# Head attention from split halves on four row tiles, a fourth stage slot, and a new order of the steps

## What was changed

Three parts. (1) The stage has four slots instead of three. (2) The head stage keeps queries and context as bf16 halves in their own 32 rows and makes each score of three matmuls on the 32-row tile of its head; it works in four parts (row tile and column half), with the layout of the attention stages: four banks of transposed scores, maxima added by a matmul of ones, and one bank of sums that ScalarE copies out. The placement, the stacking DMAs and the constant rows go. (3) All lists of steps up to the head stage are in a new order, and conversions change their place and engine. In the attention stages the step `rows` has one wait more; their division reads the bank of the sums as before.

```diff
-SLOTS = 3
+SLOTS = 4
 attn0 DVE
-Y0 Y1 T0 T1 L000 P00 L010 P01 P10 P11 S00 .. M0 P02 P12 S10 .. M1 L041 L051 S20 S21 S22 S23 M2
-P03 P13 Q0 L061 S30 S31 S32 S33 M3 L070 L071 C0 Q1 C1 L081 Q2 C2 Q3 C3 A0 N0 A1 N1
+Y0 Y1 T0 T1 L000 P00 L010 P01 P10 P11 S00 .. M0 P02 P12 S10 .. M1 P03 P13 S20 S21 S22 S23 M2 S30
+S31 S32 S33 M3 Q0 C0 Q1 C1 Q2 C2 Q3 C3 A0 N0 A1 N1
 attn0 ACT
+T0 T1 L000 L010 P00 L011 P01 P10 L020 L001 P11 c0 P02 P12 R0 L030 E00 c1 E01 L021 L031 P03 E02 P13 R1 E03 L050 E10
+E11 E12 L040 L051 V0 V1 E13 L060 L041 R2 E20 E21 E22 E23 C0 R3 E30 C1 E31 E32 E33 L080 C2 C3 L090 L081
 feature ACT
-y0 y1 L090 L100 L110 e0 e1 e2 e3
+L061 L100 y0 y1 e0 e1 e2 L070 e3 L101 L091 L071
 mlp PE
-H H k0 k1 H k2 T0 T1 H g00 ..
+H T0 T1 g00 ..
 mlp ACT
-T0 T1 f00 f01 L120 q0 L121 .. a2 L141 a3 O0 O1 L150 L151 L160 L161
+L110 T0 T1 L111 f00 L120 f01 q0 L130 .. L140 .. a3 L141 O0 O1
 attn1 ACT
-T0 T1 P00 P10 P01 P11 R0 ..
+L150 L121 T0 T1 L151 P00 P10 P01 L131 P11 R0 E00 R1 L160 P12 V0 P02 L161 V1 ..
 head PE
+H H k0 k1 s00 s01 s02 s03 s10 r0 s11 t00 s12 s13 t01 s20 n00 r1 s21 t10 s22 n01 s23 t11 n10 s30 r2 t20 s31 n11 s32
+t21 s33 n20 r3 t30 n21 t31 n30 n31
 head_tensor
-        nc.tensor.matmul(h.A[n % 3][:, :], m.q_stack_y[0:96, r, u, tile * P:(tile + 1) * P],
-                         m.k_context[0:96, r, u, :], start=True, stop=True).then_inc(s.ha_full, 1)
+    def scores(v, n):                       # two heads of one pair, 32 rows each
+        for k, (a, b) in enumerate(((0, 0), (0, 1), (1, 0))):
+            for j in range(2):
+                ...
+                ins = nc.tensor.matmul(h.A[(at + j) % 3][:, :], y[a][r, u, rows_m], c[b][r, u, :], start=(k == 0),
+                                       stop=(k == 2))
+    def scores_t(v, kk):
+        pe.wait_ge(s.h_qmax, v + 1)
+        if v or kk:
+            pe.wait_ge(s.h_exp, 8 * v + 4 * kk)
+        for j in range(2):
+            at, k = slice(j * S, (j + 1) * S), 2 * kk + j
+            for n, (a, b) in enumerate(((0, 0), (0, 1), (1, 0))):
+                for r in range(G):
+                    nc.tensor.matmul(h.B[r][:, at], c[a][heads[r], u, k * P:(k + 1) * P], y[b][heads[r], u, cols], ...)
+        ...                                 # then ones16 x negrow into the same banks
+    def sums(v, kk):                        # numerators and denominators, one bank
+        ...
 head_scalar
+    def take_sums(v):
+        act.wait_ge(s.h_sums, 2 * v + 2)
+        nc.scalar.copy(h.taken[:, v % 2, :], h.sums[:, :]).then_inc(s.h_taken, 1)
 head_vector
+    def quotient(part):
+        nc.vector.reciprocal(h.rden, h.taken[:, part % 2, S:2 * S]).then_inc(s.h_rden, 1)
+        nc.vector.tensor_tensor(h.quot, h.taken[:, part % 2, 0:S], h.rden, ALU.mult).then_inc(s.h_quot, 1)
+        ins = nc.vector.tensor_tensor(m.x[:, u, cols], m.x[:, u, cols], h.quot, ALU.add)
```

More of the change, by code:

```diff
@@ L102 @@
         "PE": """
-T0 T1 H H H P00 P01 P10 P11 S0 B0 P02 P12 R0 S1 M0 V0 R1 B1 M1 V1 S2 W0 P03 P13 R2 B2 M2 S3 W1 R3 B3 M3 W2 O0 O1
-W3 O2 O3
+T0 T1 H P00 P01 P10 H P11 B0 S0 P02 P12 R0 M0 S1 P03 P13 R1 S2 B1 M1 V0 V1 S3 B2 W0 R2 M2 R3 W1 B3 M3 W2 O0 W3 O1 O2
+O3
 """.split(),
         "ACT": """
-T0 T1 L000 P00 L010 P01 L001 P10 P11 L011 L020 P02 L021 P12 R0 E00 E01 E02 E03 L030 V0 R1 E10 E11 E12 E13 L031 V1
-L040 P03 P13 c0 R2 E20 E21 E22 E23 L050 C0 c1 R3 E30 E31 E32 E33 C1 L060 L080 C2 C3
+T0 T1 L000 L010 P00 L011 P01 P10 L020 L001 P11 c0 P02 P12 R0 L030 E00 c1 E01 L021 L031 P03 E02 P13 R1 E03 L050 E10
+E11 E12 L040 L051 V0 V1 E13 L060 L041 R2 E20 E21 E22 E23 C0 R3 E30 C1 E31 E32 E33 L080 C2 C3 L090 L081
 """.split(),
         "DVE": """
-Y0 Y1 T0 T1 L000 P00 L010 P01 P10 P11 S00 S01 S02 S03 M0 P02 P12 S10 S11 S12 S13 M1 L041 L051 S20 S21 S22 S23 M2
-P03 P13 Q0 L061 S30 S31 S32 S33 M3 L070 L071 C0 Q1 C1 L081 Q2 C2 Q3 C3 A0 N0 A1 N1
+Y0 Y1 T0 T1 L000 P00 L010 P01 P10 P11 S00 S01 S02 S03 M0 P02 P12 S10 S11 S12 S13 M1 P03 P13 S20 S21 S22 S23 M2 S30
+S31 S32 S33 M3 Q0 C0 Q1 C1 Q2 C2 Q3 C3 A0 N0 A1 N1
 """.split(),
@@ L127 @@
         "PE": """
-H H k0 k1 H k2 T0 T1 H g00 g01 g10 g11 g20 g21 g30 g31 o0 o1 o2 o3
+H T0 T1 g00 g01 g10 g11 g20 g21 g30 g31 o0 o1 o2 o3
 """.split(),
         "ACT": """
-T0 T1 f00 f01 L120 q0 L121 f10 f11 q1 h0 f20 f21 q2 h1 L130 f30 f31 q3 a0 L131 h2 a1 h3 L140 a2 L141 a3 O0 O1 L150
-L151 L160 L161
+L110 T0 T1 L111 f00 L120 f01 q0 L130 f10 f11 q1 h0 f20 L140 f21 q2 f30 h1 q3 a0 h2 a1 f31 h3 a2 a3 L141 O0 O1
 """.split(),
         "DVE": """
-Y0 Y1 f00 f01 L120 f10 L121 p00 p01 f11 p02 p03 f20 p10 t00 p11 f21 p12 t01 p13 p20 f30 p21 f31 t10 p22 t02 p30 t11 p23 t12
+Y0 Y1 f00 f01 f10 p00 p01 f11 p02 p03 f20 p10 t00 p11 f21 p12 t01 p13 p20 f30 p21 f31 t10 p22 t02 p30 t11 p23 t12
 p31 p32 t20 p33 t21 t22 t30 t31 t32 A0 N0 A1 N1
@@ L140 @@
         "PE": """
-H H k0 k1 H k2 T0 T1 H P00 P10 P01 S0 B0 P11 R0 S1 M0 V0 R1 B1 M1 P02 V1 P12 S2 W0 R2 B2 M2 P03 P13 S3 W1 R3 B3
-M3 O0 W2 O1 W3 O2 O3
+H H T0 T1 k0 k1 H P00 P10 P01 S0 B0 P11 R0 S1 M0 P02 P12 R1 V0 V1 S2 P03 W0 B1 R2 M1 P13 S3 B2 M2 W1 R3 B3 M3 W2 W3
+O0 O1 O2 O3
 """.split(),
         "ACT": """
-T0 T1 P00 P10 P01 P11 R0 E00 E01 E02 E03 V0 R1 E10 E11 E12 E13 P02 V1 P12 R2 E20 E21 E22 E23 C0 P03 P13 R3 C1 E30
-E31 E32 E33 C2 C3 L180
+L150 L121 T0 T1 L151 P00 P10 P01 L131 P11 R0 E00 R1 L160 P12 V0 P02 L161 V1 E01 E02 E03 P03 E10 E11 R2 P13 E12
+E13 E20 E21 E22 C0 E23 R3 E30 E31 E32 C1 E33 C2 C3
 """.split(),
         "DVE": """
-Y0 Y1 T0 T1 P00 P10 P01 S00 S01 S02 S03 M0 P11 S10 S11 S12 S13 M1 P02 P12 S20 S21 S22 S23 M2 Q0 C0 P03 P13 S30 S31
-S32 S33 M3 Q1 C1 w Q2 C2 Q3 C3 A0 N0 A1 N1
+Y0 Y1 T0 T1 P00 P10 P01 S00 S01 S02 S03 M0 P11 S10 S11 S12 S13 M1 P02 P12 S20 S21 S22 S23 M2 Q0 P03 P13 S30 S31 S32
+S33 M3 C0 Q1 C1 w Q2 C2 Q3 C3 A0 N0 A1 N1
 """.split(),
@@ L188 @@
         "Pool": """
-I M K N0 y0 L001 L011 L020 L021 L030 L031 B0 C0 Z S C1 N1 N2 N3 y3 L130 L131 L140 L141 L150 L151 B1 L160 L161 N4 y4
-L180 L181 L170 L171 N5 G L270 L271 L280 L281
+I M K N0 L011 L001 L020 L021 y0 C0 L031 C1 B0 L030 S N1 N2 L120 L141 L130 N3 y3 L140 L121 L131 L160 L151 B1 L150
+L161 N4 L190 y4 L180 L181 L170 L171 N5 G L270 L271 L280 L281
 """.split(),
@@ L371, in __init__ @@
         self.h_exp = sem("h_exp")
-        self.h_den = sem("h_den")
-        self.h_num = sem("h_num")
+        self.h_sums = sem("h_sums")
+        self.h_taken = sem("h_taken")
         self.h_rden = sem("h_rden")
@@ L484, in load @@
             sp.dma_start(m.stage[:, n % SLOTS, half], source[:, half]).then_inc(s.w_in[n % SLOTS][part], 16)
[L486 to L492, removed]
     for i in range(NT):
@@ L506, in load_sync @@
     sp.dma_start(m.gate_w[:, :, :], dram["gate_w"]).then_inc(s.gate_w_in, 16)
[L507 to L510, removed]
+    for n in range(4, MOE0 + 2):
         load(n)
@@ L554, in ones_pool @@
     ins.then_inc(s.constants, 1)
[L557 to L568, removed]
+IDENTITY, MASKS, ONES = 1, 4, 7
 def selection_pool(pool, nc, m, s):
@@ L830, in rows @@
         wait_taken(item, 3)
+        wait_reduced(item, 3)
         wait_row_taken(item)
@@ L1330, in __init__ @@
         self.norm = NORM["head"]
[L1331 to L1335, removed]
+        self.A, self.B = m.banks[0:3], m.banks[3:7]
+        self.num, self.den = m.banks[7][:, 0:S], m.banks[7][:, S:2 * S]
+        self.sums = m.banks[7]
+        self.mrow = self.B[0][:, :].bitcast(BF16)[:, 0:S]
         self.scale = float(HD) ** -0.5
-        self.prob = m.work[:, :].rearrange("p (k r n) -> p k r n", k=KC, r=G)
+        self.prob = m.work[:, :].rearrange("p (b k r n) -> p b k r n", b=2, k=2, r=G)
@@ L1338, in __init__ @@
         spare = m.split[:, :, :, :].rearrange("p w c n -> p (w c n)").bitcast(F32)
-        self.rden, self.quot = spare[:, 0:H], spare[:, H:2 * H]
+        self.taken = spare[:, 0:2 * H].rearrange("p (b n) -> p b n", b=2)
+        self.rden, self.quot = spare[:, 2 * H:2 * H + S], spare[:, 2 * H + S:3 * H]
     @staticmethod
[L1342 to L1354, removed]
@@ L1357, in hex_numbers, with tile_and_half @@
[L1357 to L1362, removed]
+    def tile_and_half(v):
+        return v // 2, v % 2
 def head_tensor(pe, nc, m, s):
     h = HeadAttention(m)
[L1368 to L1381, removed]
-            pe.wait_ge(*h.copied(s, u, r))
-        if n == 0:
-            pe.wait_ge(s.context_stacked, 16 * 12)
-            pe.wait_ge(s.context_ones, 1)
-        if n >= 3:
-            pe.wait_ge(s.ha_free, n - 2)
-        nc.tensor.matmul(h.A[n % 3][:, :], m.q_stack_y[0:96, r, u, tile * P:(tile + 1) * P],
-                         m.k_context[0:96, r, u, :], start=True, stop=True).then_inc(s.ha_full, 1)
-    def rows(u, half):
-        n = 2 * u + half
-        pe.wait_ge(s.h_negmax, n + 1)
-        if n:
-            pe.wait_ge(s.h_qmax, n)
-        for i in range(8):
-            ins = nc.tensor.transpose(h.mrow[96:98, i * P:(i + 1) * P], m.negmax[:, half, i, :], m.ident16[:, :])
-        ins.then_inc(s.h_mrow, 1)
-    def scores_t(u, i):
```

(172 more changed lines are left out.)

74 lines of the change are left out of this document (18 added, 56 removed).

## What the kernel has to compute

```python
x = x + attn0(layernorm(x))              # causal, 16 heads of 32, projections 512x512
x = x + xattn0(layernorm(x), ctx, ctx)   # softmax over features, "feature"
x = x + ffn_fp8(layernorm(x))            # 512 -> 2x2048 -> 512, "mlp"
x = x + attn1(layernorm(x))              # 16 heads of 32, not causal
x = x + xattn1(layernorm(x), ctx, ctx)   # "head", below
x = x + experts(layernorm(x))            # top 2 of 8 and a shared expert

def xattn1(q, k, v):                     # b = 8, d = c = 256, m = n = 512, h = 8
    qh, kh, vh = [a.reshape(b * h, 32, 512) for a in (q, k, v)]
    qk = einsum('bdm,bdn->bmn', qh, kh) * 32 ** -0.5    # 512x512 scores over 32 rows, per head
    return einsum('bmn,bcn->bcm', softmax(qk, -1), vh).reshape(b, 256, 512)
```

## Where the time went without the edit

| what | us |
|---|---|
| median of 3 runs | 393.5 |
| the profiled execution, device time | 390.47 |
| its span on the slowest core (core 2) | 388.8 |
| PE / DVE / ACT / POOL busy in that span | 313.8 / 230.9 / 172.4 / 90.3 |

### One profiled run, no edit

How to read it: one execution, slowest core, us unless ns; L and a number is a source line. 1 busy time by engine, 2 the same in 40 slices (tenths; PEclk the granted TensorE clock), 3 DMA queues, 4 the chain that set the end, 5 groups by cost and what they waited for, 6 DMA issues and landing times.

```text
span 388.8 us, 7038 instructions; the slowest of 8 cores (382.3 to 388.8 us)
## 1 busy us (share of the span) xinstructions
PE 313.8 (81%) x2870; PEld 204.8 (53%) x2888; DVE 230.9 (59%) x405; ACT 172.4 (44%) x267; POOL 90.3 (23%) x72
## 2 busy tenths in 40 slices
PE   3678664889985960868766979989999999999996
PEld 2553342474774350535433832216977676876773
DVE  4443679677469541251556899847345686754563
ACT  2445252335159724124303378882155646524330
POOL 4162766010100069700000430610000000006600
PEclk9998886889999895789889899999999999999999
DMA  7998573599220007920000000181202446671001
GB/s 130 298 236 311 138 213 142 178 330 303 82 75 34 3 1 234 332 94 0 2 2 0 2 3 0 36 314 60 83 2 81 164 153 254 219 217 54 0 2 54
DMA packets 10704, 46.97 MB, mean 121 GB/s; under 512 B 1568, under 2 KB 1568, under 8 KB 10672
## 3 DMA queue, kind: packets, MB, share of 16 engines
q1 hardware_dynamic: 10672, 46.52, 37.8%
HBM read 45.12 MB, written 0.52 MB: 117 GB/s over the span
## 4 chain that ended last, share of the span: by engine, by line
PE 60%; DVE 15%; ACT 8%; issue 7%; DMA 6%; POOL 2%; SPq 0%; DVEq 0%; ACTq 0%; POOLq 0%
PE bank L1622 19%; PE bank L1635 9%; PE bank L881 5%; PE bank L790 5%; PE bank L1415 3%; PE bank L631 3%; DMA sb_stage<-mlp_w 3%; PE bank L896 2%; DMA sb_stage<-attn_w 2%; POOL sb_wreg L467 2%; PE bank L798 2%; PE bank L1107 2%; DVE sb_rowmax L1493 2%; PE bank L1410 2%; DMA sb_stage<-moe_w 2%
## 5 line engine op out<-in xcount | busy, mean ns | idle before, releaser
L467 POOL TENSOR_TENSOR sb_wreg<-sb_stage,sb_wreg 128x1024 bf16<-128x1024 f32 (+1 forms) x16 | 38.0, 2393 | 106.8 <-ACT sb_wreg L445 105.5
L1622 PE MATMUL bank<-sb_yhi_reg,sb_freg 128*128 128x256 bf16 x256 | 44.9, 273 | 0.7 <-DVE sb_ylo_reg L1695 0.7
L609 POOL TENSOR_TENSOR sb_rstd<-sb_var,sb_neghalf 128x1 f32<-128x1 f32 x12 | 8.2, 679 | 142.2 <-DVE sb_var L597 142.2
L790 PE MATMUL bank<-sb_yhi_reg,sb_wreg 128*128 128x256 bf16 x128 | 25.6, 293 | 16.3 <-DVE sb_ylo_reg L974 12.2
L445 ACT CAST sb_wreg<-sb_stage 128x1024 bf16<-128x1024 f32 (+1 forms) x28 | 33.9, 1226 | 9.4 <-PE bank L1635 6.4
L1622 PE MATMUL bank<-sb_ylo_reg,sb_freg 128*128 128x256 bf16 x128 | 34.9, 273 | 0.0
L1622 PE MATMUL bank<-sb_yhi_reg,sb_wreg 128*128 128x256 bf16 x192 | 33.8, 273 | 0.0
L631 PE MATMUL bank<-sb_ident 128*128 128x128 bf16 x480 | 31.8, 230 | 1.8 <-DVE sb_bn L593 1.8
L631 PEld LDWEIGHTS bank<-sb_ident 128*128 128x128 bf16 x480 | 30.7, 104 | 4.1 <-DVE sb_bn L593 2.3
L445 ACT CAST sb_freg<-sb_stage 128x1536 bf16<-128x1536 f32 x16 | 23.1, 1468 | 12.0 <-DMA sb_stage<-moe_w 11.8
L1622 PEld LDWEIGHTS bank<-sb_yhi_reg,sb_freg 128*128 128x128 bf16 x256 | 25.0, 98 | 4.3 <-DVE sb_ylo_reg L1695 0.9
(11 more groups left out here) (183 smaller groups left out, 661.4 us busy)
## 6 DMA issues: line engine op xcount, KB each, us to landing
sb_stage<-moe_w SPq DMA_DIRECT2D x28, 768.0 KB, 5.9
sb_stage<-mlp_w SPq DMA_DIRECT2D x16, 768.0 KB, 9.5
sb_stage<-attn_w SPq DMA_DIRECT2D x16, 512.0 KB, 9.8
sb_x<-x SPq DMA_DIRECT2D x2, 256.0 KB, 3.1
sb_bias_o<-attn_bo SPq DMA_DIRECT2D x1, 512.0 KB, 13.4
sb_context<-ctx SPq DMA_DIRECT2D x1, 512.0 KB, 14.4
sb_ct<-ctx_t SPq DMA_DIRECT2D x1, 512.0 KB, 9.5
sb_k_context<-sb_c_hi SPq DMA_DIRECT2D x8, 64.0 KB, 12.8
```

Source lines behind the costliest of these rows:

```text
L467: nc.gpsimd.tensor_tensor(there[1], whole, there[0], ALU.subtract).then_inc(s.lo[n % SLOTS][part], 1)
L790: ins = nc.tensor.matmul(bank[:, 0:S], stat, mov, start=(c == 0 and n == 0), stop=(c == KC - 1 and n == 2))
L1622: ins = nc.tensor.matmul(bank[t % 2][:, 0:S], w[which][:, c, :], y[:, c, :], start=(c == 0 and k == 0), stop=(c == KC - 1 and k == 2))
```

## Forecast, written ahead of the run

Up to the head stage, conversions waiting for transfers ahead of chain steps, not any engine's work, were taken as the bound. 7 + 8 + 5 = 20 us, less 1.5: 393.5 - 18.5 = 375 us, 8 times in 10 between 364 and 384.

## Measured

Change in run time: -4.0%.

The kernel after takes 377.4 us (median of 4, 376.96 to 377.77) against 393.4 us before: ratio 0.9598, 95% interval 0.9549 to 0.9647, 16 us less. Its profiled execution took 377.73 us, with a span of 376.0 us on the slowest core (core 3).

What follows compares the result with a forecast made beforehand.

Steps and rivals of the forecast that it cites:

- 7 us from attn0: In attn0, the late load gets its own slot and its conversion moves to ScalarE: 7 of 12.7 us won.
- 8 us ahead of attn1: Ahead of attn1, ScalarE no longer stands for a slot and a transfer while normed rows are ready: 8 of 10 us.
- 5 us from the head stage: In the head stage, an earlier start of scores and shorter sums and reciprocal at the end win 5 us.
- 1.5 us for mlp: In mlp, 1.5 us lost: ScalarE gets conversions ahead of T0 and PE loses its warming.
- fear that ScalarE would stand there instead: In attn0, ScalarE may wait for the load as VectorE did, so only 7 of 12.7 us were counted.
- the work of TensorE even: In the head stage, scores add at most 6 us of PE; dropped placement, copies and maxima turns save about 6 us.
- the two ends: Head stage: scores start about 2 us sooner, and 4 us are won after the last exponentials.
- The 4 us at the end: Head stage, after the last exponentials: half of 4.50 us of sums and of a 3.35 us reciprocal left, saving 4 us.

## Review

### Why the prediction came out near although one of its terms had the wrong sign

The forecast was 375 us, made of 7 us from attn0, 8 us ahead of attn1 and 5 us from the head stage, less 1.5 us for mlp. Measured were 377.4 us, 16 us less than before. The main cause of the gain is that the lists and the fourth slot took waits for weights out of the two attention stages: with the old head stage put back and all else new the kernel took 370.4 us, 22 us less than before. The new head stage then gave 7 of them back.

- **attn0, forecast 7 us, measured 11.4** on the slowest cores, 9.6 on average over eight. The forecast saw VectorE standing at a conversion whose load came late (10.19 and 2.54 us in the chain) and took only 7 us, for fear that ScalarE would stand there instead. It did not: the stage ran with no transfer in its chain, at a clock of 0.96 instead of 0.79. It named the wrong load: VectorE had two conversions in a row there, the second halves of loads 4 and 5, and the transfer of 10.19 us and the conversion of 2.54 us are those of load 5, issued when load 2 was converted. Nor does the change give it a slot of its own; with four slots it follows load 1 instead of load 2. The new lists alone, with three slots, brought the stage from 77.3 to 69.1 us; the slot alone to 76.1, and VectorE still stood 2.41 and 3.74 us ahead of the two conversions (3.15 and 3.74 before). So what mattered were the lists, most likely that the maxima no longer stand behind conversions in VectorE's; no run moved those by themselves. The remaining 2.9 us (80.2 to 77.3) are mostly a matter of which core was slowest: with the new head stage alone the average over eight cores went from 78.2 to 77.2 us.
- **Ahead of attn1, forecast 8 us, measured 8.0.** From the first addition of mlp to the first projection it was 19.1 us and is 11.1. Either half of the change does this: with the old lists and four slots it is 8.0 us, with the new lists and three slots 10.3. With three slots a wait of 4.00 us follows ahead of the second group of projections, so only both together clear the stage.
- **The rest of attn1, not in the sum, 4.4 us.** From the first projection to the first addition it was 59.4 us and is 55.0. The new order and a clock of 0.91 instead of 0.87 stand beside it; they were not separated.
- **mlp, forecast 1.5 us lost, measured 0.7 us gained** with the feature stage.
- **The head stage, forecast 5 us gained, measured 11.6 us lost in the stretch and 5 to 7 us in the whole kernel.** This is the step that failed: "I count 5 us". It set the work of TensorE even (busy 52.1 us of the stretch before, 54.6 after), added what the two ends would save, and priced nothing between them. At the start 3.0 us were saved, where 2 were forecast (the first maximum comes 6.6 instead of 9.6 us into the stage). The 4 us at the end did not come: the sums fell from 4.50 to 1.98 us, but the reciprocal of 3.35 us had run beside them, and from the last exponential to the experts it is 10.2 us instead of 11.0. From the last maximum to the last exponential 5.4 us were won that nobody had counted (13.4 to 8.0). All this was lost between the first and the last of the 32 maxima, 44.1 us instead of 23.2, for two reasons.
  The first is shown. Pool ran three subtractions in a row from just when VectorE negates the third set of maxima; two steps that take 0.19 us took 3.14 and 3.02 us, and the product behind them 1.61 instead of 0.43. With the subtractions elsewhere the two steps took 0.19 us, the stretch of the maxima 36.6 us, the stage 61.8 instead of 67.8 to 69.0 us, and the kernel 370.0 us in one undisturbed execution: 6 to 7 of the 11.6 us. The kernel with the new head stage alone, where only one of the two steps was held, lies between them: 65.6 us. The forecast put no price on Pool's work beside VectorE's; the row of before that could have warned is the stage's first split of halves, 3.43 us in the chain beside Pool and 0.61 in the kernel after without it.
  The second is read from the traces alone. Without that wait the maxima still span 36.6 us, 13.4 more than before, and VectorE still stands 10.5 us ahead of them for scores (12.6 in the kernel after, 1.4 before). Two things are new there. The clock stands at 0.50 (1.2 GHz) for 17 us from the first scores on, 13.6 us on other cores, and pieces of 1.05 us for a pair of scores stand in the chain where later ones are 0.74; the new TensorE list leaves out four groups of filler products between the norm and the first scores, and TensorE was busy 0.97 of the 3.00 us ahead of them. And in TensorE's list four of the eight steps of sums now stand ahead of the last scores, where it was three of sixteen. The clock is not all of it: with the subtractions moved the last sixteen maxima span 21.8 us instead of 12.6, with the clock low for only 3.4 of them. No run put the filler back or changed that order, so the shares stay open. That the two heads of a pair hold each other up was tried: issued one behind the other the kernel took 376.2 and 376.9 us, no clear difference.

So the total landed 2.4 us from the forecast by luck: two errors offset each other. On the cores profiled the stretches outside the head gave 24.4 us instead of 13.5, 10.9 more than said; the head was 16.6 us worse than said (11.6 lost instead of 5 gained); that makes 12.8 us of the 18.5 forecast, where the profiled executions differ by 12.7 and the median times by 16.

The Trainium skill, "SBUF — State Buffer", section "Who interferes with whom", says that VectorE and Pool share a pair of ports under an exclusive lock, that a VectorE instruction with two SBUF inputs contends with a Pool instruction that reads SBUF, that one in a mode with both ports blocks or is blocked for the whole instruction, and that maxima (tensor_reduce) do not contend. The trace agrees: the small steps end with Pool's subtractions, the product with two SBUF inputs took 1.61 and 1.79 instead of 0.43 us, and the maxima took 686 ns on average, 680 before. The first of the two small steps has one SBUF input, so the rule reaches it only if it ran in a mode with both ports, which no run here shows.

### What to carry to other kernels

A conversion that waits for a transfer should not stand in a list ahead of steps on the chain; move it before buying a buffer, and buy the buffer where the transfer itself is asked for late: here each alone gave 12 us of the kernel and both 20. The lists gave theirs in both attention stages, the buffer almost only in the second. When an order changes, look up what each engine's neighbour on a shared resource does at that moment: work that costs nothing by its own row can take a stage's smallest steps from 0.2 to 3 us. Before adding up two steps as saved, look whether they ran beside each other: here a reciprocal of 3.35 us ran beside 4.50 us of sums, and halving both gave 0.8 us. And a total near the forecast says nothing about its terms; compare stage by stage, and on all cores, as the slowest one is not the same in every kernel.

### What the runs showed of the hardware that was not expected

- Two VectorE steps on 128x8 elements took 3.14 and 3.02 us beside Pool's subtractions of 3.11 us, and 0.19 us without: they wait for a whole Pool instruction each, one behind the other.
- Products on 32-row tiles kept TensorE busy 1.63 of 2.00 us, and its clock stood at 0.50 (1.2 GHz) all the same, from about their start on, for 17 us on three of the eight cores and 13.6 us on the others. With the two heads issued one behind the other TensorE was busy 2.00 of 2.00 us, and the clock stood at 0.50 for 13.7 to 17.1 us. The old head's products of 96 rows, put back among the new lists, ran at 1.00 through the whole stage on three cores (busy 50.9 of 58.6 us on the slowest); on the other five the clock fell once or twice, for 3.4 us each time.
- A wait of VectorE lengthened a fall of TensorE's clock: in the head stage's second fall it stood at 0.50 for 10.2 us where two steps of 3 us were held, for 6.8 us where one was, for 3.4 us where neither was.
